# Selective scan: where the two halves of a softplus are added, and when the next projection runs

### What does this kernel compute?

```python
xc = silu(conv1d(x @ x_proj_w.T) + conv_b)          # 512 channels
delta = softplus(x @ dt_proj_w.T + dt_proj_b)       # 512 channels
# per channel d and state s (16 states), over 1024 steps t:
h = exp(delta * A[d, s]) * h + delta * B[t, s] * xc
y = sum_s(h * C[t, s]) + D * xc
return y @ out_proj_w.T
```

### Which lines change?

ScalarE's relu, formerly written from `psP` into `dt` in SBUF, is written back over `psP` in place. VectorE's add then reads `psP` and `soft` where it read `dt` and `soft`; both write `dt`. The waits that guard `dt` against overwriting (its copies to the replicas, the multiply that made `dtx`) go with the write, from ScalarE's relu to VectorE's add. As `psP` is now held until the add, the projection of x for the block after waits for that add and is issued one quad later.

```diff
+    PE_SPREADS = 1
+    SPREADS = 4 * PE_SPREADS
@@ vector, behind unit SUM_AT
                 if k < DB and at == SUM_AT + (FIRST_CONV_AT if k == 1 else 0):
+                    for m in range((k - 1) * GC, k * GC):
+                        wait_replicas(dve, dtq_loaded, m)
+                    dve.wait_ge(spread_first, SPREADS)
+                    dve.wait_ge(dtx_ready, done(k - 1))
                     dve.wait_ge(soft_steps, soft_count(k, 4))
-                    nc.vector.tensor_tensor(dt[:, :], dt[:, :], soft[:, :], ALU.add).then_inc(dt_ready, 1)
+                    nc.vector.tensor_tensor(dt[:, :], psP[:, :], soft[:, :], ALU.add).then_inc(dt_ready, 1)
@@ scalar, softplus, part 1
-                    for m in range((d - 1) * GC, d * GC):
-                        wait_replicas(act, dtq_loaded, m)
-                    act.wait_ge(spread_first, 4)
-                    act.wait_ge(dtx_ready, done(d - 1))
-                    ins_ = nc.scalar.activation(dt[:, cols], source, ACT.Relu, bias=bias)
+                    act.wait_ge(soft_steps, soft_count(d, 1))
+                    ins_ = nc.scalar.activation(source, source, ACT.Relu, bias=bias)
@@ tensor
-                if d < DB - 1 and k % NQ == 1:
-                    pe.wait_ge(soft_steps, soft_count(d, 2))
+                if d < DB - 1 and k % NQ == 2:
+                    pe.wait_ge(dt_ready, done(d))
                     for piece in range(2 * CB):
                         project(("x", d + 1), piece)
@@ tensor, mix of the first blocks
-                        pe.wait_ge(soft_steps, soft_count(DB - 1, 2))
+                        pe.wait_ge(dt_ready, done(DB - 1))
```

### What did one profiled run look like?

How to read it: one execution, slowest core, us unless ns; L and a number is a source line. 1 busy time by engine, 2 the same in 40 slices (tenths; PEclk the granted TensorE clock), 3 DMA queues, 4 the chain that set the end, 5 groups by cost and what they waited for, 6 DMA issues and landing times. The chain is left out here.

```text
span 580.4 us, 5327 instructions; the slowest of 8 cores (576.0 to 580.4 us)
## 1 busy us (share of the span) xinstructions
PE 403.0 (69%) x1732; PEld 139.7 (24%) x1732; DVE 458.3 (79%) x445; ACT 291.3 (50%) x447; POOL 265.4 (46%) x190
## 2 busy tenths in 40 slices
PE   0954599999999999878595772667268532523966
PEld 0630012222222222153431220221022200200633
DVE  6158979889899873386764799979999999999266
ACT  0430067778778779807163482564358333432042
POOL 2450100003103000017101899789999999994061
PEclk9985579999999999988895886787578675766789
DMA  7258391220320000000019803920680265000002
GB/s 212 62 155 219 125 211 44 53 74 4 76 67 10 23 14 11 17 0 0 0 22 227 267 0 47 195 49 0 113 178 0 45 130 114 1 0 0 1 1 72
DMA packets 29483, 41.19 MB, mean 71 GB/s; under 512 B 7904, under 2 KB 21024, under 8 KB 29456
## 3 DMA queue, kind: packets, MB, share of 16 engines
q1 hardware_dynamic: 29456, 40.85, 30.7%
HBM read 17.80 MB, written 5.47 MB: 40 GB/s over the span
## 5 line engine op out<-in xcount | busy, mean ns | idle before, releaser
L524 DVE TENSOR_REDUCE attn_maxima<-attn_p 128x1 f32<-128x1024 f32 x128 | 149.9, 1217 | 26.1 <-PE attn_p L688 24.1
L610 ACT ACTIVATE attn_probs<-attn_p 128x512 f32<-128x512 f32 x256 | 132.6, 622 | 65.9 <-PE attn_p L700 51.6
L1110 POOL TENSOR_TENSOR scan_in<-scan_dtxq,scan_bq 128x1024 f32<-128x1024 f32 x63 | 146.6, 2350 | 35.7 <-DMA scan_dtxq<-scan_dtx 34.3
L1303 ACT ACTIVATE scan_decay<-scan_dtq,const_a 128x1024 f32<-128x1024 f32 x63 | 70.4, 1117 | 110.7 <-DVE scan_hc L1191 86.0
L1180 DVE TENSOR_TENSOR_SCAN scan_decay<-scan_decay,scan_in 128x1024 f32<-128x1024 f32 x48 | 109.7, 2286 | 13.5 <-POOL scan_in L1110 13.4
L1415 PE MATMUL scan_y_sum<-scan_hc,const_fold 128*32 128x512 f32 x256 | 47.0, 871 | 73.1 <-DVE scan_hc L1191 73.1
L714 PE MATMUL attn_p<-attn_probs,attn_v 128*32 128x512 f32 x512 | 69.1, 612 | 0.9 <-ACT attn_probs L610 0.8
L686 PE MATMUL attn_p<-attn_k,attn_q_lo 64*128 64x512 bf16 x128 | 55.1, 432 | 20.2 <-DVE attn_maxima L524 11.1
L449 POOL TENSOR_SCALAR attn_max_parts<-attn_maxT 128x32 bf16<-128x32 f32 x8 | 1.7, 218 | 139.2 <-DVE attn_maxT L531 139.2
L1191 DVE TENSOR_TENSOR scan_hc<-scan_decay,scan_cq 128x1024 f32<-128x1024 f32 x48 | 58.8, 1225 | 4.8
L688 PE MATMUL attn_p<-attn_k,attn_q_hi 64*128 64x512 bf16 x128 | 55.2, 433 | 0.0
(11 more groups left out here) (176 smaller groups left out, 522.2 us busy)
## 6 DMA issues: line engine op xcount, KB each, us to landing
scan_dtq<-scan_dt SPq DMA_DIRECT2D x15, 512.0 KB, 8.2
scan_dtxq<-scan_dtx SPq DMA_DIRECT2D x15, 512.0 KB, 9.0
qk_parts<-attn_parts SPq DMA_DIRECT2D x16, 256.0 KB
attn_q_lo<-qk_parts SPq DMA_DIRECT2D x24, 128.0 KB, 3.0
attn_q_hi<-qk_parts SPq DMA_DIRECT2D x24, 128.0 KB, 3.3
attn_k<-qk_parts SPq DMA_DIRECT2D x24, 128.0 KB, 4.3
scan_bq<-bc_rows SPq DMA_DIRECT2D x4, 512.0 KB, 7.3
scan_cq<-bc_rows SPq DMA_DIRECT2D x4, 512.0 KB, 7.8
```

The source lines that it names most:

```text
L524: nc.vector.tensor_reduce(maxima[i][:, c:c + 1], psM[m % 2][:, :], AX.X, ALU.max, negate=True)\
L610: nc.scalar.activation(probs[s % 2][:, h, :], psT[BANK[GH * s + h]], ACT.Exp, scale=SCALE)\
L1110: nc.gpsimd.tensor_tensor(ins[:, n % NU, :], dtxq[:, (d * GC + g) % NSLOT, :], bq[:, sq, :], ALU.mult)\
L1303: nc.scalar.activation(decays[n % NDEC][:, :], source, ACT.Exp, scale=const.a[:, n:n + 1]).then_inc(decay_ready, 1)
```

### How long did it take before?

| what | value |
|---|---|
| median of 3 runs (lowest to highest) | 593.78 us (582.91 to 594.8) |
| the profiled execution, its own time | 582.18 us |
| its span in the trace, slowest core | 580.4 us |
| cores, shortest and longest | 576.0 and 580.4 us |
| busy: VectorE, TensorE, ScalarE, GpSimd | 458.3, 403.0, 291.3, 265.4 us |
| VectorE recurrence, 64 of about 2.28 us | 109.7 + 36.5 us |
| GpSimd scan input, 63 | 146.6 us |
| GpSimd C multiply, 16 | 37.7 us |
| VectorE add of the softplus halves, three | 4.37, 2.05 and 2.05 us |

### What was predicted before the run?

VectorE and GpSimd, nearly level, pace the scan; VectorE gains at most 4.9 us, of which 3.5 was expected, so 583 us become 580. The range reaches to before's upper runs less the gain; within 2%: 0.92.

### Did it help?

The edit saved 0.66% of the run time.

The change makes the kernel faster by a little: the ratio of the times is 0.9934, with a 95% interval of 0.9911 to 0.9957, about 3.9 us. The medians of all 20 runs of each were 582.06 us after and 586.03 us before. Executions of either kernel now and then land 10 us or more higher, as two of the first three runs of before did (hence their median of 593.78 us), and the ratio leaves slow runs out. The profiled execution spans 576.2 us where it was 580.4.

A forecast was written before the change was run, and what follows sets the result against it.

The forecast's parts named there:

- The add and GpSimd exclude each other, and from PSUM the add costs 1.2 us: VectorE's add, both sources in SBUF, waits until GpSimd's running instructions end; reading one from PSUM, it takes 1.2 us.
- At most 4.9 us for VectorE: VectorE's three adds in the scan: 4.37, 2.05 and 2.05 us, 8.5 together, become 3.6, gaining at most 4.9.
- Not all of the first add's 3.2 us can be kept, as GpSimd sets the pace next: Behind the first add, GpSimd's next inputs come at most 1.2 us sooner, so VectorE can't keep all 3.2 us.
- All of the second and third add's 0.8 us each is kept: Second and third adds in the scan: each priced at 1.2 us in place of 2.05, with no loss behind them named.
- 3.5 us in sum: Whole kernel: expected gain of 3.5 us, below VectorE's most of 4.9, as VectorE and GpSimd pace each other.
- GpSimd gets back 1.22 us of idle time ahead of each `dtx`, 3.7 us in all: GpSimd in the scan: the 1.22 us it stood idle ahead of each `dtx` multiply is regained, 3.7 us in all.
- ScalarE's relu costs about the same in place: ScalarE's relu, written over `psP`: costs about the same as before, and ScalarE has idle time.
- The later projection of x costs nothing: TensorE's projection of x, 5.39 us, moves to where TensorE waits anyway for the third quad's states; read late in the fourth.
- the 590 us that were feared from it: Strongest slower way: later projection delays TensorE's sums or next convolution up to 5.4 us in two blocks; slower had 0.03.
- The level, 580 us: Whole kernel: forecast time of 580 us, counted from a start of 583 us.

### Why was the prediction right, and where a step of it was off?

The main cause: VectorE's add of the softplus halves, with both sources in SBUF, could not run beside GpSimd's instructions. On the profiled core it stood in VectorE's order between two units for 4.37, 2.05 and 2.05 us, though its work takes 1.21 us. With one source in PSUM it takes 1.21 to 1.22 us on all eight cores, beside GpSimd's instructions, 4.8 us less in sum. With the add left in SBUF and GpSimd made to wait while it ran, it took 1.21 us too, so it was the overlap with GpSimd and not the form that cost the time. The kernel became faster by 0.66% (ratio 0.9934, 0.9911 to 0.9957), about 3.9 us.

- **The add and GpSimd exclude each other, and from PSUM the add costs 1.2 us.** Right. It was read from the timeline before: the add ended 1.09 us after GpSimd's inputs at the first place and 1.08 us at the second. Those figures are a little under the 1.21 us that the add took alone, which changes nothing in the sum, as 1.2 us was used. The Trainium skill, page "SBUF — State Buffer", section "SBUF: two separate sides", gives the rule: VectorE's second SBUF port pair is GpSimd's only one, and an instruction of VectorE with two SBUF inputs and a GpSimd instruction that reads SBUF shut each other out. This case's traces agree: 1.35 to 4.37 us beside GpSimd, 1.21 us without it; and where the add got in first, on two cores, GpSimd's two inputs took 5.62 and 5.64 us in place of 4.63.
- **At most 4.9 us for VectorE.** 4.8 were measured, by the profiled cores of the two kernels. But 3.2 us at the first add were not there to win on every core: on two of eight it had taken only 1.35 and 2.06 us, and there the three adds together gained 1.8 and 2.5 us.
- **Not all of the first add's 3.2 us can be kept, as GpSimd sets the pace next.** Right in kind. By the starts of the recurrences on one core (core 5) the first add brought 3.16 us, and 1.17 were lost again within the next six units, mostly at a new wait of VectorE for GpSimd (1.05 us on that core). The inputs did come 1.2 us sooner, but to keep only that was too low: 2.0 us stayed (3.16 less 1.17), because VectorE had started on the next input 0.9 us after it was ready and used up that lag as well.
- **All of the second and third add's 0.8 us each is kept.** The sum took this for granted, and here it was off by a little: 0.41 us of the second was given back within the following block. Only the third was kept whole.
- **3.5 us in sum.** 3.35 us by the steps of core 5, 3.8 us by the scan's median over eight cores, 3.9 us by the times. That it came so near is in part luck: 3.5 was picked between 4.9 and the 2.9 us that are left if the first add keeps 1.2, and two misses worked against each other: the first add kept 0.8 us more than that, and 0.4 us of the second was lost.
- **GpSimd gets back 1.22 us of idle time ahead of each `dtx`, 3.7 us in all.** Mostly: it fell to nothing at the first place and to 0.38 us at each of the others, so 2.9 us were regained.
- **ScalarE's relu costs about the same in place.** Right: 1.07 us in place, 1.10 us before.
- **The later projection of x costs nothing.** Right, and the 590 us that were feared from it did not come: moved by itself, in the kernel before, it gave a ratio of 1.001 (0.9994 to 1.0027). It does hold TensorE's fold of the first block's third quad until 357.71 us, a microsecond and a half behind the end of the multiply that the fold needs (354.92 us and 1.23 long), and no engine waits for that.
- **The level, 580 us.** It was counted from 583 us, near the lower runs of before, whose median over 20 runs was 586.03 us; the median after was 582.06 us, inside the range.

How the gain divides between VectorE and GpSimd is seen by doing the add from PSUM twice: of the 3.6 us of extra VectorE time about 1.9 us appeared in the run time (ratio 0.9967 to the kernel before, 0.9939 to 0.9995). This interval overlaps that of the change, but the steps of the recurrences agree with it: 2.0 us more in the median over the eight cores. By the timeline the extra add is nearly free at the first place, where GpSimd paces, costs 0.9 us at the second, and at the third its full 1.26 us, with the wait for the first of the two adds.

### What carries over to other kernels?

Look at the maximum as well as the median of an instruction that runs only a few times: the same add, on the same amount of data, at 2.05 and 4.37 us says that it waits inside its own duration, and the timeline of the other engine tells for whom. When VectorE and GpSimd run side by side, give VectorE's two-source instructions one source in PSUM where a producer can leave it there at no cost. When two engines run nearly level, price a gain on one of them only up to the slack of the other: here 3.2 us at one place became 2.0.

### What was not expected?

At the first add the wait was, on most cores, not for one GpSimd instruction but for a run of them. GpSimd still had the rest of one input and all of the next to do, and the add got in only when GpSimd stopped, for want of the add's own result. On the profiled core and five others the first add took 3.9 to 4.4 us in this way. On core 7 of the kernel before it came out the other way (timeline of that core, GpSimd and VectorE):

```profile
350.46 5.62 POOL L1110 TENSOR_TENSOR scan_in<-scan_dtxq,scan_bq 128x1024 f32<-128x1024 f32 x2
```

```profile
351.82 2.06 DVE L1201 TENSOR_TENSOR scan_dt<-scan_dt,scan_soft 128x1024 f32<-128x1024 f32 x1
```

Here the two inputs took 5.62 us, where they take 4.63 on the profiled core: the add slipped in between them and the second input waited about 1 us for it. On core 0 the add did the same; it began only 0.2 us before the first input ended, and took 1.35 us. The moment at which the add began does not decide it: that was 1.36 us into the two inputs on core 7 and 1.35 us on the profiled core. With only the projection moved, the add slipped in on five cores of eight (2.04 us), and not on three. What decides at such a boundary which engine goes first was not tried, nor whether the move has a part in it.
